# Four unread products in each late step of the second attention, and three banks for its last transposed scores

## The chip, the core and the metric

The program runs on one core of a Trainium2 chip. The core has a matrix engine (PE, with its weight loads shown apart as PEld), a vector engine (DVE), an activation engine (ACT), a general engine (POOL) and a queue engine (SP). The metric is the device time of one execution in microseconds (us). The kernel before took 633.9 us, the median of three runs (631.52 to 637.0).

## The reference, cut

`x` is eight sequences of 256 tokens with 128 features. It goes through two layers of attention and feed-forward, each with a residual and a layer norm. The change touches the third of these four stages, the softmax attention with 16 heads of 8 features:

```python
q, k, v = jnp.split(x @ W_qkv, 3, axis=-1)        # 16 heads of 8
q, k = _rope(q, k)
att = jnp.einsum('bhtd,bhsd->bhts', q, k) / math.sqrt(DH)
att = att + jnp.triu(jnp.full((T, T), -jnp.inf), 1)
w = jax.nn.softmax(att, axis=-1)
y = jnp.einsum('bhts,bhsd->bhtd', w, v)
x = _layernorm(x + y.transpose(0, 2, 1, 3).reshape(B, T, d) @ W_o)
```

Behind it stands a feed-forward part with eight experts of 256 hidden units, of which the two best are used (`silu(x W1) * (x W2)`, then `W3`, weighted by a gate).

## The kernel before

The kernel is one program of four stages: `attention0`, `feed_forward0`, `attention1` and `experts1`. Each engine has its own instruction list in an order written out by hand, and the engines are tied together by semaphores only.

`attention1` is one software pipeline over 8 x 16 = 128 heads (`NH`). Every engine runs the same loop, `for g in range(FIRST, LAST)`, from g = -23 to 141, and one step g does pieces of several heads:

- The scores of head g + 23 (`a_S`), from which DVE takes the row maxima (L1172). They end at step 104, so later steps have none.
- The transposed scores of head g (`a_ST`, L1330 and L1334: a 256-column and a 128-column product with 64 rows of weights). ACT takes their exponential into `f_w` (L1143), and POOL then zeroes what lies above the diagonal (L1096).
- Every fourth step, three steps behind a group of four heads, their product with V (L1357, 16 rows in the trace, into `a_YP`). ACT copies it (L1149), PE transposes it at lag 6 (L1366, into `a_MI`), and DVE divides by the sum (L1194, L1199).
- Once in 16 steps PE transposes the block's result (L1373, `a_TR`), ACT copies it (L1153), PE projects it (L1380, `a_PJ`), and DVE adds the residual (L1205) and normalises.
- The maxima of a block go to PE (L1344), ACT (L1138) and by a DMA (`a_q<-a_mT`) into the rows that the transposed scores read. For the last block PE transposes them at step 108, and step 112 waits for the DMA.

The last head is at step 127. Steps 128 to 141 hold the tail: at 129 a transpose and block 6's projection, at 130 the transposes for `experts1` (L927) and the last product with V, at 133 the last `a_MI` transpose, at 135 the last `a_TR`, at 138 the last projection. The other steps of the tail issue nothing on PE. `experts1` starts on PE (L59 to L61, the products `f_H`) when the last residual has been added.

The transposed scores alternate between the PSUM banks `ST[0]` and `ST[1]`. From step `ALONE` = 108 on, when no plain scores are left, they go round four banks: `ST[0]`, `ST[1]`, `S[0]`, `S[1]`. There a step waits for an exponential finished four heads before.

Before the pipeline is full, `score_pair` computes two heads' scores at a time and puts unread bf16 products of 256 columns behind them (L1276). Their inputs are `mask_b` and `ident_b`, and nothing reads what they write to `YP`.

Of the kernel before, what the change touches and what calls it, by code (L numbers as in the profile page):

```python
# [945 lines left out]
def attention1(nc, mem, dr):  # L946
# [8 lines left out]
    with ctx:  # L955
# [26 lines left out]
        S = [ctx.enter_context(nc.psum_tensor(f"a1_S{i}", [P, 512], F32)) for i in range(2)]  # L982
        ST = [ctx.enter_context(nc.psum_tensor(f"a1_ST{i}", [P, 512], F32)) for i in range(2)]
# [13 lines left out]
        st_ready, e_ready, p_ready = sem("st_ready"), sem("e_ready"), sem("p_ready")  # L997
# [22 lines left out]
        ALONE = 4 * ((NH - AHEAD + 5) // 4)  # L1020
# [2 lines left out]
            return (S + ST)[h % 4] if h < AHEAD else S[h % 2]  # L1023

        def st_bank(g):
            return (ST + S)[g % 4] if g >= ALONE else ST[g % 2]

        def prep_at(g, lag=0):
            for at, k in PREP.items():
# [14 lines left out]
        def head_at(g):  # L1044
            return g if 0 <= g < NH else None
# [64 lines left out]
        def _(act):  # L1110
            act.wait_ge(*before)
            for g in range(FIRST, LAST):
# [26 lines left out]
                if head_at(g) is not None:  # L1139
                    act.wait_ge(st_ready, g + 1)  # L1140
                    if g >= 8:
                        act.wait_ge(y_ready, (g - 8) // 4 + 1)
                    act.activation(PT[:, g % 8, :], st_bank(g)[:, 0:SW], ACT.Exp, scale=D1 ** -0.5).then_inc(e_ready, 1)  # L1143
# [90 lines left out]
        def _(pe):  # L1234
            pe.wait_ge(*before)
            def bank_free(uses, use):
                at = uses.index(use)
                if at == 0:
                    return
                k, b = uses[at - 1]  # L1240
                if k == "x":
                    pe.wait_ge(mem["xT_ready"], b + 1)
                elif k == "m":
                    pe.wait_ge(mT_ready, b + 1)
                elif k == "z":
                    pe.wait_ge(yT_ready, b + 1)
                elif k in "qk":
                    pe.wait_ge(mem["rb_ready"], 2 * b + "qk".index(k) + 1)
                elif k == "v":
                    pe.wait_ge(pj_read, b + 1)  # L1250
                else:
                    pe.wait_ge(res_ready, b + 1)
# [25 lines left out]
            for g in range(FIRST, LAST):  # L1278
# [33 lines left out]
                if head_at(g) is not None:  # L1312
                    b, hh = divmod(g, H1)
                    j, par = divmod(hh, 2)
                    if hh == 0:
                        pe.wait_ge(m_rows, 16 * (b + 1))
                    if ALONE <= g < ALONE + 4:
                        pe.wait_ge(e_ready, g - 1)
                        pe.wait_ge(max_done, NH)
                    elif g >= 2:  # L1320
                        pe.wait_ge(e_ready, g - 3 if g >= ALONE else g - 1)
                    else:
                        pe.wait_ge(max_done, AHEAD)
                    rows = slice(64 * par, 64 * par + 64)
                    qq, kk = q4[b % BUFS][rows, j * L:(j + 1) * L], k4[b % BUFS][rows, j * L:(j + 1) * L]
# [3 lines left out]
                if head_at(g) is not None:  # L1329
                    pe.matmul(st_bank(g)[:, 0:L], kk[:, 0:P], qq[:, 0:L], start=True, stop=True)  # L1330
                if h is not None:
                    pe.matmul(S[h % 2][:, L:SW], sq[:, 0:P], sk[:, 0:P], start=False, stop=False, skip_group_check=True)
                if head_at(g) is not None:
                    pe.matmul(st_bank(g)[:, L:SW], kk[:, P:L], qq[:, P:L], start=True, stop=True).then_inc(st_ready, 1)  # L1334
# [12 lines left out]
                if q is not None:  # L1347
# [5 lines left out]
                    for t in range(2):  # L1353
                        for i4 in range(4):
# [3 lines left out]
                                          start=(t == 0), stop=(t == 1), skip_group_check=True)  # L1358
# [17 lines left out]
                if b is not None:  # L1376
                    bank_free(PJ_USES, ("o", b))
                    pe.wait_ge(yT_ready, b + 1)
                    for t in range(2):
                        i = pe.matmul(PJ[:, t * D:(t + 1) * D], yT[:, t * P:(t + 1) * P], mem["a1_wo"][:, :], start=True, stop=True)  # L1380
                    i.then_inc(o_ready, 1)
        mem["x_done"], mem["before"] = (x_done, NB), (res_ready, NB)


# [232 lines left out]
def program(nc, dr, out):  # L1617
# [5 lines left out]
    with ctx, nc.Block() as block:  # L1623
# [29 lines left out]
        with ctx2:  # L1653
# [30 lines left out]
            def load_layer1(sp):  # L1684
# [10 lines left out]
                [(half("f1_w", k), half("f1_w_h", k), half("f1_w_l", k), in_f1, WC // 2)] for k in range(2)]  # L1695
            feed_forward0(nc, mem, dr)
            attention1(nc, mem, dr)
            experts1(nc, mem, dr, out)

# [69 lines left out]
```

## Time and profile before

| | us |
|---|---|
| median of three runs | 633.9 |
| lowest, highest | 631.52, 637.0 |
| profiled execution, its own time | 635.56 |
| its span (first to last instruction) | 633.7 |
| PE busy, DVE busy, ACT busy, POOL busy | 576.3, 404.8, 266.4, 226.7 |

The profile is one execution. A row of the timeline gives the start, the duration, the engine, the line, what is written from what, the shape, how many instructions were merged, and in brackets how long the engine was idle before and which instruction released it. PE's matmuls are pipelined, and the duration of one reaches past the start of the next. What one costs in a stream is therefore read from the distance of the starts. Columns of a windows row are busy times of the engines with instruction counts, then `PEclk`, the granted TensorE clock (1.00 is 2.4 GHz and 0.50 is 1.2 GHz), the share of DMA time and GB/s.

### The profile page before, as it was taken

The numbers are of one execution on the slowest core, as the hardware profiler recorded it, in microseconds if no ns is written. First come the engines' busy times: TensorE is split into PE (matmuls) and PEld (weight loads), VectorE is DVE, ScalarE is ACT, GpSimd is POOL, SyncE is SP. The second block draws the span as 40 slices with busy tenths as digits, with TensorE's granted clock in tenths as the row PEclk, the third lists the DMA queues.
The fourth block names the chain that finished last, engine by engine and source line by source line (L and its number), as shares of the span: only waits on it lengthen the run. The fifth ranks groups of instructions, "written<-read, shape, count | busy, mean of one in ns | idle before, by whom it ended". The sixth has DMA issues, their size and how long they took to land.

```text
span 633.7 us, 11896 instructions
## 1 busy us (share of the span) xinstructions
PE 576.3 (91%) x4428; PEld 447.1 (71%) x4428; DVE 404.8 (64%) x1057; ACT 266.4 (42%) x531; POOL 226.7 (36%) x327
## 2 busy tenths in 40 slices
PE   3899999999987799999789999999889999999994
PEld 3657667766756599899556666665558888888883
DVE  2477877787764733554657788877246666666655
ACT  3586755575630322220055555555632222222220
POOL 2264545554320535363735555554510000000000
PEclk9699999999978999999959999999869999999999
DMA  5953131223000600002221221220000000000000
GB/s 208 324 197 122 69 134 67 102 100 125 10 1 0 252 1 1 1 2 68 70 74 49 63 63 48 68 73 4 4 1 0 2 1 18 1 18 2 1 18 17
DMA packets 25352, 37.64 MB, mean 59 GB/s; under 512 B 3536, under 2 KB 15568, under 8 KB 24912
## 3 DMA queue, kind: packets, MB, share of 16 engines
q1 hardware_dynamic: 25296, 36.89, 17.5%
q8 instruction: 36, 0.59, 0.4%
q14 instruction: 20, 0.16, 0.1%
HBM read 10.01 MB, written 1.05 MB: 17 GB/s over the span
## 4 chain that ended last, share of the span: by engine, by line
PE 63%; DVE 18%; issue 8%; ACT 3%; POOL 3%; DMA 2%; SPq 2%; POOLq 0%; DVEq 0%; ACTq 0%
PE f_O L1611 7%; PE f_O L801 6%; PE f_H L59 5%; PE f_H L61 5%; PE f_H L60 5%; PE a_MI L485 5%; DVE a_UA L366 4%; PE a_S L1328 4%; PE a_Y L437 4%; PE a_YP L1357 3%; PE a_S L1336 3%; PE a_PJ L59 2%; DVE a_m L1172 2%; PE a_S L423 2%; DVE a_rr L357 2%
## 5 line engine op out<-in xcount | busy, mean ns | idle before, releaser
L226 POOL TENSOR_TENSOR a_Y<-a_Y 128x256 f32<-128x256 f32 x64 | 59.5, 933 | 97.0 <-ACT a_Y L265 97.0
L366 DVE SCALAR_TENSOR_TENSOR a_UA<-a_UA,a_mask 128x768 f32<-128x768 f32 x64 | 68.3, 1075 | 27.1 <-ACT a_UA L273 26.6
L1172 DVE TENSOR_REDUCE a_m<-a_S 128x3 f32<-128x384 f32 x117 | 63.7, 554 | 31.6 <-PE a_S L1336 26.5
L1479 ACT ACTIVATE f_sg<-f_H 128x512 f32<-128x512 f32 x64 | 38.2, 597 | 103.1 <-PE f_H L61 103.1
L1557 DVE TENSOR_TENSOR f_hid<-f_H,f_sg 128x512 f32<-128x512 f32 x64 | 44.3, 692 | 53.2 <-PE f_H L61 43.1
L273 ACT ACTIVATE a_UA<-a_S,a_one 128x768 f32<-128x768 f32 x64 | 57.6, 900 | 44.8 <-PE a_S L424 44.6
L1096 POOL TENSOR_SCALAR_AFFINE_SELECT f_w<-f_w 128x256 f32<-128x256 f32 x128 | 51.8, 407 | 67.9 <-ACT f_w L1143 67.7
L1143 ACT ACTIVATE f_w<-a_ST 128x384 f32<-128x384 f32 x118 | 56.9, 493 | 39.7 <-PE a_ST L1334 39.7
L1611 PEld LDWEIGHTS f_O<-f_w,f_hid 128*128 128x128 f32 x512 | 65.9, 191 | 8.1 <-issue 3.3
L1611 PE MATMUL f_O<-f_w,f_hid 128*128 128x128 f32 x512 | 67.8, 276 | 2.0 <-DVE f_acc L1535 2.0
L437 PE MATMUL a_Y<-a_UA,a_V 128*64 128x256 f32 (+1 forms) x512 | 58.4, 351 | 0.0
L801 PEld LDWEIGHTS f_O<-w,f_hid 128*128 128x128 f32 x384 | 48.4, 191 | 3.2
L801 PE MATMUL f_O<-w,f_hid 128*128 128x128 f32 x384 | 48.6, 275 | 0.0
L1328 PE MATMUL a_S<-a_k,a_q 64*128 64x256 f32 x105 | 41.4, 394 | 6.3 <-DVE a_m L1172 4.2
L1330 PE MATMUL a_ST<-a_q,a_k 64*128 64x256 f32 x118 | 45.7, 397 | 0.6 <-DMA a_q<-a_mT 0.4
L437 PEld LDWEIGHTS a_Y<-a_UA,a_V 128*64 128x64 f32 x512 | 32.2, 141 | 15.5 <-issue 1.7
L707 ACT ACTIVATE f_hid<-f_H,b 128x512 f32<-128x512 f32 x24 | 16.5, 687 | 57.0 <-PE f_H L61 57.0
L1328 PEld LDWEIGHTS a_S<-a_k,a_q 64*128 64x128 f32 x105 | 19.9, 190 | 24.3 <-DVE a_m L1172 12.6
L747 DVE TENSOR_SCALAR f_hid<-f_H,b 128x512 f32<-128x512 f32 x24 | 17.7, 748 | 28.5 <-PE f_H L61 28.5
L1459 POOL TENSOR_TENSOR f_rstd<-f_var,f_neghalf 128x4 f32<-128x4 f32 x4 | 4.0, 1007 | 86.6 <-DVE f_var L516 86.6
L485 PE MATMUL a_MI<-a_wog,a_YN 128*128 128x128 f32 x256 | 32.1, 286 | 1.9 <-DVE a_YN L343 1.9
L485 PEld LDWEIGHTS a_MI<-a_wog,a_YN 128*128 128x128 f32 x256 | 30.8, 201 | 3.0 <-DVE a_YN L343 3.0
(282 smaller groups left out, 1390.0 us busy)
## 6 DMA issues: line engine op xcount, KB each, us to landing
a_q<-a_c_h SPq DMA_DIRECT2D x16, 256.0 KB, 2.5
a_q<-a_c_l SPq DMA_DIRECT2D x16, 256.0 KB, 2.6
a_k<-a_c_h SPq DMA_DIRECT2D x16, 256.0 KB, 2.5
a_k<-a_c_l SPq DMA_DIRECT2D x16, 256.0 KB, 2.6
f_w<-in_f_w SPq DMA_DIRECT2D x1, 2048.0 KB, 8.8
a_q<-a_c_h SPq DMA_DIRECT2D x16, 128.0 KB
a_q<-a_c_l SPq DMA_DIRECT2D x16, 128.0 KB
a_k<-a_c_h SPq DMA_DIRECT2D x16, 128.0 KB
```

The source lines that it names most:

```text
L226: pool.tensor_tensor(Y2[:, v % 2, j, :], Y[:, v % 2, j, :], Y[:, v % 2, j, :], ALU.mult).then_inc(y2_ready, 1)
L273: act.activation(UA[:, j % 4, :, :], S[j % 2][:, :, 0:SW], ACT.Square, bias=one_col[:, 0:1], scale=0.25).then_inc(sq_done, 1)
L366: dve.scalar_tensor_tensor(UA[:, j % 4, :, :], UA[:, j % 4, :, :], 1.0, mask[:, None, :].to_broadcast([P, 2, SW]), ALU.add, ALU.mult).then ...
L437: i = pe.matmul(YP[j % 2][64 * par:64 * par + 64, t * P:L], V[:, v % 2, t, h * E0:(h + 1) * E0], UA[:, j % 4, par, cols], start=(t == 0), ...
L485: i = pe.matmul(MI[:, t * D:(t + 1) * D], YN[:, k, t * P:(t + 1) * P], w_og[:, k, :], start=(k == 0), stop=(k == NPAIR - 1))
L801: k = pe.matmul(O[i % 2][:, t * D:(t + 1) * D], hid[:, i % 2, c, t * P:(t + 1) * P], w2[:, c, :], start=(c == 0), stop=(c == NC - 1))
L1096: pool.affine_select(out=v, in_=v, compare_op=ALU.is_ge, fill=0.0, base=0, pattern=[[0, 2], [1, P]], channel_multiplier=-1).then_inc(p_rea ...
L1143: act.activation(PT[:, g % 8, :], st_bank(g)[:, 0:SW], ACT.Exp, scale=D1 ** -0.5).then_inc(e_ready, 1)
L1172: dve.tensor_reduce(m3[:, b % 2, h % H1, :], s_bank(h)[:, 0:SW].rearrange("p (a n) -> p a n", a=3), AX.X, ALU.max).then_inc(max_done, 1)
L1328: pe.matmul(S[h % 2][:, 0:L], sq[:, P:L], sk[:, 0:L], start=True, stop=False, skip_group_check=True)
L1330: pe.matmul(st_bank(g)[:, 0:L], kk[:, 0:P], qq[:, 0:L], start=True, stop=True)
L1611: k = pe.matmul(O[r % 2][:, t * D:(t + 1) * D], hid[:, r % 2, f, t * P:(t + 1) * P], w3[:, (r % NE1) * FC1 + f, :], start=(f == 0), stop=( ...
```

## The change

From step 108 on, each step of the PE list ends with four bf16 products of 256 columns. Their weights are `ident_b`, their moving operand is `mask_b`, and they write to bank `S[1]`, which nobody reads in this stage any more. There are 34 such steps, 108 to 141, so 136 products.

`S[1]` thereby leaves the round of the transposed scores, which now go `ST[0]`, `ST[1]`, `S[0]`. The step waits for the exponential three heads before instead of four, and the first three steps of the round (four before) wait for the predecessor's and for the last maximum.

```diff
         def st_bank(g):
-            return (ST + S)[g % 4] if g >= ALONE else ST[g % 2]
+            return (ST[0], ST[1], S[0])[(g - ALONE) % 3] if g >= ALONE else ST[g % 2]
...
-                    if ALONE <= g < ALONE + 4:
+                    if ALONE <= g < ALONE + 3:
                         pe.wait_ge(e_ready, g - 1)
                         pe.wait_ge(max_done, NH)
                     elif g >= 2:
-                        pe.wait_ge(e_ready, g - 3 if g >= ALONE else g - 1)
+                        pe.wait_ge(e_ready, g - 2 if g >= ALONE else g - 1)
...
                     i.then_inc(o_ready, 1)
+                if g >= ALONE:
+                    for _ in range(4):
+                        pe.matmul(S[1][:, 0:256], mem["ident_b"][:, :], mem["mask_b"][:, 0:256], start=True, stop=True)
```

First place, PE at steps 114 to 117, a period of four heads in the last block. A row is a line number, the operation, what it writes and reads, the shape and the count; the copies on ACT, DVE and POOL are not in this list. Before:

```order
L1330 MATMUL a_S<-a_q_3,a_k_3 128x256
L1334 MATMUL a_S<-a_q_3,a_k_3 128x128
L1357 MATMUL a_YP<-f_w,a_V 32x256 x4
L1357 MATMUL a_YP<-f_w,a_V 32x128 x4
L1330 MATMUL a_S<-a_q_3,a_k_3 128x256
L1334 MATMUL a_S<-a_q_3,a_k_3 128x128
L1330 MATMUL a_ST<-a_q_3,a_k_3 128x256
L1334 MATMUL a_ST<-a_q_3,a_k_3 128x128
L1330 MATMUL a_ST<-a_q_3,a_k_3 128x256
L1334 MATMUL a_ST<-a_q_3,a_k_3 128x128
L1366 MATMUL a_MI<-ident,w 128x128 x2
```

The same four steps after:

```order
L1384 MATMUL a_S<-mask_b,ident_b 128x256 x4
L1330 MATMUL a_ST<-a_q_3,a_k_3 128x256
L1334 MATMUL a_ST<-a_q_3,a_k_3 128x128
L1384 MATMUL a_S<-mask_b,ident_b 128x256 x4
L1330 MATMUL a_S<-a_q_3,a_k_3 128x256
L1334 MATMUL a_S<-a_q_3,a_k_3 128x128
L1384 MATMUL a_S<-mask_b,ident_b 128x256 x4
L1330 MATMUL a_ST<-a_q_3,a_k_3 128x256
L1334 MATMUL a_ST<-a_q_3,a_k_3 128x128
L1366 MATMUL a_MI<-ident,w 128x128 x2
L1384 MATMUL a_S<-mask_b,ident_b 128x256 x4
```

The second fence begins behind the product with V of step 114. Nothing has changed its place; four new products stand between any two heads that followed each other directly.

Second place, PE from step 129 to the start of `experts1`. Before:

```order
L1366 MATMUL a_MI<-ident,w 128x128 x2
L1380 MATMUL a_PJ<-a_wo,w 128x128 x2
L927 MATMUL a_S<-ident,X 128x128 x4
L1357 MATMUL a_YP<-f_w,a_V 32x256 x4
L1357 MATMUL a_YP<-f_w,a_V 32x128 x4
L1366 MATMUL a_MI<-ident,w 128x128 x2
L1373 MATMUL a_TR<-ident,w 128x128 x2
L1380 MATMUL a_PJ<-a_wo,w 128x128 x2
```

And after, from step 130 on:

```order
L927 MATMUL a_S<-ident,X 128x128 x4
L1357 MATMUL a_YP<-f_w,a_V 32x256 x4
L1357 MATMUL a_YP<-f_w,a_V 32x128 x4
L1384 MATMUL a_S<-mask_b,ident_b 128x256 x12
L1366 MATMUL a_MI<-ident,w 128x128 x2
L1384 MATMUL a_S<-mask_b,ident_b 128x256 x8
L1373 MATMUL a_TR<-ident,w 128x128 x2
L1384 MATMUL a_S<-mask_b,ident_b 128x256 x12
L1380 MATMUL a_PJ<-a_wo,w 128x128 x2
L1384 MATMUL a_S<-mask_b,ident_b 128x256 x16
```

The chain of the tail now has 12, 8, 12 and 16 of the new products behind its links, the last 16 ahead of the first product of `experts1`.

## Rows read from the trace of the kernel before

**Rows 1.** The page: granted TensorE clock in 40 slices of 15.8 us, in tenths.

```profile
PEclk9699999999978999999959999999869999999999
```

**Rows 2.** Windows: length, busy (count) of PE, PEld, DVE, ACT, POOL; PEclk, DMA, GB/s.

```profile
443.00:453.60 10.60, 8.69 (x93) 5.56 (x91) 3.62 (x19) 7.40 (x20) 5.68 (x15) 0.99 0.02 5
453.60:467.00 13.40, 11.61 (x77) 7.03 (x77) 4.03 (x18) 5.30 (x14) 4.03 (x10) 0.50 0.00 1
467.00:470.30 3.30, 1.54 (x8) 0.93 (x8) 1.00 (x5) 0.81 (x2) 0.00 (x0) 0.99 0.00 0
470.30:475.60 5.30, 5.26 (x21) 4.32 (x21) 2.75 (x9) 2.48 (x3) 0.79 (x3) 0.68 0.01 3
```

**Rows 3.** PE's timeline at full clock, steps 105 to 108.

```profile
441.21 0.44 PE L1366 MATMUL a_MI<-ident,w 128*128 128x128 f32 x2
441.58 0.38 PE L1330 MATMUL a_ST<-a_q,a_k 64*128 64x256 f32 x1
...
441.95 0.86 PE L1357 MATMUL a_YP<-f_w,a_V 128*32 128x256 f32 x16
442.74 0.39 PE L1330 MATMUL a_ST<-a_q,a_k 64*128 64x256 f32 x2
...
443.12 0.39 PE L1344 MATMUL a_TR<-ident,a_mx 128*32 128x128 f32 x2
```

**Rows 4.** PE's timeline at full clock, a projection and steps 114 to 117.

```profile
447.69 0.68 PE L1380 MATMUL a_PJ<-a_wo,w 128*128 128x128 f32 x4
448.30 0.38 PE L1330 MATMUL a_S<-a_q,a_k 64*128 64x256 f32 x1
...
449.46 0.38 PE L1330 MATMUL a_S<-a_q,a_k 64*128 64x256 f32 x1
449.47 0.38 PE L1330 MATMUL a_ST<-a_q,a_k 64*128 64x256 f32 x1
...
450.76 0.44 PE L1366 MATMUL a_MI<-ident,w 128*128 128x128 f32 x2 [0.62 <-ACT w L1149]
```

**Rows 5.** PE's timeline, the unread bf16 products at the stage's start.

```profile
299.70 1.25 PE L1276 MATMUL a_YP<-mask_b,ident_b 128*128 128x256 bf16 x10
300.89 0.38 PE L1269 MATMUL a_ST<-a_k,a_q 64*128 64x256 f32 x2
...
304.40 0.38 PE L1276 MATMUL a_YP<-mask_b,ident_b 128*128 128x256 bf16 x2
304.73 0.38 PE L1269 MATMUL a_ST<-a_k,a_q 64*128 64x256 f32 x2
```

**Rows 6.** PE's timeline, the tail and the start of the experts.

```profile
464.97 1.51 PE L1357 MATMUL a_YP<-f_w,a_V 128*32 128x256 f32 x16
466.99 0.46 PE L1366 MATMUL a_MI<-ident,w 128*128 128x128 f32 x2 [0.50 <-ACT w L1149]
468.16 0.41 PE L1373 MATMUL a_TR<-ident,w 128*128 128x128 f32 x2 [0.72 <-DVE w L1199]
469.14 0.68 PE L1380 MATMUL a_PJ<-a_wo,w 128*128 128x128 f32 x4 [0.56 <-ACT w L1153]
470.34 0.68 PE L59 MATMUL f_H<-a_xh,f_w_h 128*128 128x512 f32 x1 [0.52 <-DVE RES L1205]
...
474.78 0.95 PE L1581 MATMUL f_G<-f_wg,a_xT 128*128 128x8 f32 x8
475.59 0.48 PE L59 MATMUL f_H<-a_xh,f_w_h 128*128 128x512 f32 x1
...
476.14 0.39 PE L61 MATMUL f_H<-a_xl,f_w_h 128*128 128x512 f32 x1
476.37 0.39 PE L59 MATMUL f_H<-a_xh,f_w_h 128*128 128x512 f32 x1
```

**Rows 7.** ACT's timeline at the start of the experts.

```profile
471.95 1.28 ACT L1479 ACT_TABLE_LOAD   x1 [2.96 <-PE f_H L61]
473.25 0.60 ACT L1479 ACTIVATE f_sg<-f_H 128x512 f32<-128x512 f32 x1
```

## The prediction

> **What bounds the kernel now.** I read the page first for where PE's clock is low, then windows over the changed stretch, then PE's timeline in it, and last the rows of the unread products that the kernel already has at the start of this stage.
>
> The granted clock is at nine tenths or more in most slices. It dips in four places, and the last of them, in the two slices from 443 to 475 us, is the changed stretch [rows 1]. Step 108 ends its scores at 443.12, where PE turns to the maxima [rows 3], and the first product of the experts starts at 470.34 [rows 6]. So the changed steps take 27.2 us. The windows cut this into three [rows 2]. From 443.0 to 453.6 the clock is 0.99, and PE is busy 8.69 of 10.6 us. From 453.6 to 467.0 the clock is 0.50, which is 1.2 GHz, and PE is busy 11.61 of 13.4 us. From 467.0 to 470.3 it is full again, and PE is busy 1.54 of 3.3 us. PE therefore idles 1.9 + 1.8 + 1.8 = 5.5 us in the stretch and is at work for 21.7 us, of which 11.6 at half clock. ACT, DVE and POOL are busy for 13.5, 8.7 and 9.7 us of the 27.3. The waits that end last are PE's for copies by ACT [rows 4, 6]. The stretch is thus bound by PE with short waits for ACT, and the clock makes its second half dearer. Before the clock fell, PE was 82% busy by the window, and the wait of 0.62 us for ACT's copy stood once in four heads [rows 4]. The experts begin at half clock too: the mean from 470.3 to 475.6 is 0.68 [rows 2].
>
> **What the pieces cost on PE at full clock.** I take distances of starts. One head's transposed scores: 441.95 - 441.58 = 0.37 us. A pair of transposes: 441.58 - 441.21 = 0.37. The 16 products with V: 442.74 - 441.95 = 0.79 [rows 3]. A projection: 448.30 - 447.69 = 0.61 [rows 4]. Ten unread bf16 products and the entry into the next scores: 300.89 - 299.70 = 1.19. Two of them and the entry: 304.73 - 304.40 = 0.33 [rows 5]. The difference gives 0.86 / 8 = 0.108, say 0.109 for one, and 0.11 for the entry into a head's scores, whose own weights are not in place yet; I use 0.10 for it. A pair or a projection behind them I enter free.
>
> The Trainium skill, page "TensorE: Matmul & The Clock Gate", section "Back-to-back issue gap", gives 81 ns for one matmul in a stream of weight loads and matmuls at 128 columns and 131 ns at 512. An estimate between them is 98 ns at 256 columns, by which the 136 products would take 13.3 us instead of 14.8. The ten in [rows 5] have their own weight loads too and show 109 ns, so the row decides.
>
> **The sum, part by part.** *The 136 products:* 136 x 0.109 = 14.8 us, and 19 entries into the scores of heads 109 to 127 are 1.9, so 16.7 us of new PE work, all in PE's own order ahead of what counts.
>
> *What they do to the neighbours.* Two heads that follow each other directly, one in the upper and one in the lower 64 rows of weights, now start 0.01 us apart (449.46 and 449.47), and heads 115 to 117 are through at 450.76 - 0.62 = 450.14, 0.68 behind the first, instead of 3 x 0.37 = 1.11 [rows 4]. With full-height products between them that ends. It happens for 112/113 and three times for three heads: 0.37 + 3 x 0.43 = 1.7 us lost.
>
> *The stream after, added up in order from 443.12:* 19 heads x 0.37 = 7.0; seven `a_MI` pairs (steps 109, 113, ... 133) 2.6; six products with V (110 to 130) 4.7; the maxima 0.3; three `a_TR` pairs 1.1; three projections 1.8; the four transposes for the experts, of a projection's shape, 0.6. That is 18.1 us of old work, and with 16.7 it is 34.8 us.
>
> *Waits.* Does any remain? ACT needs for four heads four exponentials and a copy, about 1.9 us at its mean in the first window (7.40 us for 20 instructions [rows 2]), and the period is now 4 x 0.37 + 0.37 + 0.79 + 16 x 0.109 + 0.4 = 4.8 us. Each head comes 0.9 us or more after the last, so an exponential three heads back is long done and three banks cost nothing. If the new products were gone, the three heads in a row of [rows 4] could wait for one ACT instruction in each group of four, 0.37 us at most, 1.9 us in five groups. The longest waits in the tail are 0.50, 0.72, 0.56 and 0.52 us [rows 6], and 12, 8, 12 and 16 new products, 1.31, 0.87, 1.31 and 1.74 us, stand there. They cover them all and overshoot by 0.8, 0.15, 0.75 and 1.2. So the stretch is PE's stream without a gap: 34.8 against 27.2 us, +7.6. Read the other way: 16.7 added, 1.7 of pairing lost, 5.5 of idle filled, and the rest, 16.7 + 1.7 - 5.5 - 7.6 = 5.3, is what full clock saves of the 11.6 us at half clock. A stream of such pieces at half clock takes 1.6 to 1.9 times as long (the 16 products last 1.51 instead of 0.86 [rows 3, 6]), which gives 4.4 to 5.5.
>
> *The clock.* I take it to stay at 2.4 GHz. It fell where PE had gaps and its work was mostly half-height or 32 columns wide; in the new stream nearly no gap is left, and over 40% of it are products of all rows and columns. In the experts' stage, where PE has no gap, the clock is full [rows 1].
>
> *The experts' start.* Twelve `f_H` products and the gate scores last from 470.34 to 475.59, 5.25 us. At full clock one costs 476.37 - 476.14 = 0.23 and the gate scores 475.59 - 474.78 = 0.81 [rows 6], together 3.6. The thirteenth product waits for the first hidden tile: three products with their end 0.9, the table load 1.28, the activation 0.60 [rows 7] and a product on DVE of about 0.7 make 3.5. So it comes 1.6 us sooner after the start.
>
> Sum: +7.6 - 1.6 = **+6.0 us**. Behind it PE runs without a gap, so it all arrives at the end. Against the profiled execution that is 635.56 + 6.0 = 641.6. That execution was 1.7 us above the median, by which it would be 639.9. Which clock dips made up the 1.7 cannot be seen; a lighter dip in the changed stretch would have less to give back. I take **641.0 us**, 1.1% above the median. I call 1% what a measurement of this kernel can tell from no change, 6.3 us.
>
> **Bounds.** An entry may be free behind four products: -1.9. The page's 98 ns would bring -1.5. The clock may give 1 us more in the experts' start. Together the low end of this case is about 637. The high end has nothing given back in the experts' start and small waits behind entries: 643.5.
>
> **Rivals.**
> 1. *The products cost less than the sum says* (0.30). Either the entries are free or a median execution of before carries the full dip. Then the time is 637 to 640, slower by less than 1%. For it speaks that `a_MI` pairs take their weights under the products ahead; against it both differences in [rows 5].
> 2. *The clock falls all the same* (0.11). At half clock a product is about 0.21 us. If 13.4 us are again at half clock as in [rows 2], they do some 7 us of full-clock work, so the stretch is 6 us longer and the experts begin cold: 641.6 + 6 + 1.6 = 649; half as long a dip gives 645. The dip in [rows 2] began with PE 82% busy, so idle time alone doesn't explain it. The same page's section "A second HAM failure mode: psum-queue depth-cycling" says that PE's short idles between groups on cycling banks can make the clock oscillate. Three banks instead of four make such idles likelier, the added products rarer; no row of before shows the new mix.
> 3. *The products fit into PE's idle time and the time falls* (0.04). They would be free if PE idled 0.44 us in each step while waiting. It idles 5.5 us in 34 steps, 0.16 in each, so this decides only if the waits are nearly three times what the windows show. If all 16.7 us were hidden, the saved clock, 5.3 and 1.6, would give 635.56 - 6.9 = 628.7 and with the median's offset 627.
>
> The likeliest case, the whole sum, has 0.55, with its own range 639 to 643.5. The range that leaves out no more than two in ten is 636.8 to 645.5. Slower by over 1% is above 640.2: most of the first case (0.45) and rival 2 (0.11), 0.56. Within 1%: the rest of the first case, rival 1 and part of rival 3, 0.41. Faster: 0.03.
>
> **What would show it.** In the profile after, `PEclk` between 443 and 478 us is 1.00, not 0.50. The first `f_H` product starts at about 478. The four products stand 0.109 us apart with 0.2 us from the last to the next scores. The windows show PE idle for under 1 us there, and the waits for ACT's copies are gone. Heads no longer start in pairs. The thirteenth `f_H` product comes 3.6 us after the first. The prediction is wrong if the clock is at 0.5 in part of the stretch, if the fillers' spacing is not 0.109, or if the stretch lasts under 32 or over 37 us.

## The result, and the profile after

The changed kernel takes 640.94 us, the median of 14 executions, against 634.35 for the kernel before. The ratio is 1.0109, with a 95% interval of 1.0087 to 1.0132. One execution at 723.89 us is disturbed and is not in the ratio; the median without it is 640.81. The profiled execution took 639.98 us with a span of 638.2, and the profiled one of before 635.56 with 633.7.

The page of after shows the granted clock in tenths over 40 slices, as [rows 1] does for before.

```profile
PE 586.5 (92%) x4564; PEld 456.5 (72%) x4564; DVE 404.4 (63%) x1057; ACT 267.4 (42%) x531; POOL 226.4 (35%) x327
...
PEclk9799999999978999999859999999999999999999
```

The last of the four dips is gone. The windows of after, with the columns of [rows 2]:

```profile
443.00:453.60 10.60, 10.60 (x96) 7.15 (x93) 2.24 (x12) 5.67 (x15) 4.00 (x10) 1.00 0.02 5
453.60:467.00 13.40, 13.40 (x124) 8.95 (x123) 2.07 (x11) 5.86 (x14) 4.76 (x12) 1.00 0.01 2
467.00:478.00 11.00, 11.00 (x100) 9.19 (x99) 5.55 (x23) 3.44 (x8) 1.90 (x5) 1.00 0.01 1
```

The middle window of [rows 2] had PE busy 11.61 of 13.4 us at 0.50. Here PE is busy in every microsecond, at 1.00. Next PE's timeline of after, from the maxima's transposes on and then the tail (rows between are left out):

```profile
442.76 0.39 PE L1344 MATMUL a_TR<-ident,a_mx 128*32 128x128 f32 x2
442.99 0.60 PE L1384 MATMUL a_S<-mask_b,ident_b 128*128 128x256 bf16 x4
443.52 0.38 PE L1330 MATMUL a_ST<-a_q,a_k 64*128 64x256 f32 x1
...
443.89 0.44 PE L1366 MATMUL a_MI<-ident,w 128*128 128x128 f32 x2
444.17 0.60 PE L1384 MATMUL a_S<-mask_b,ident_b 128*128 128x256 bf16 x4
...
448.87 0.44 PE L1366 MATMUL a_MI<-ident,w 128*128 128x128 f32 x2
449.15 0.61 PE L1380 MATMUL a_PJ<-a_wo,w 128*128 128x128 f32 x4
449.59 0.60 PE L1384 MATMUL a_S<-mask_b,ident_b 128*128 128x256 bf16 x4
...
469.38 0.86 PE L1357 MATMUL a_YP<-f_w,a_V 128*32 128x256 f32 x16
470.17 1.48 PE L1384 MATMUL a_S<-mask_b,ident_b 128*128 128x256 bf16 x12
471.49 0.38 PE L1366 MATMUL a_MI<-ident,w 128*128 128x128 f32 x2
471.71 1.04 PE L1384 MATMUL a_S<-mask_b,ident_b 128*128 128x256 bf16 x8
472.59 0.41 PE L1373 MATMUL a_TR<-ident,w 128*128 128x128 f32 x2
...
474.59 1.91 PE L1384 MATMUL a_S<-mask_b,ident_b 128*128 128x256 bf16 x16
476.26 0.47 PE L59 MATMUL f_H<-a_xh,f_w_h 128*128 128x512 f32 x1
...
480.00 0.50 PE L59 MATMUL f_H<-a_xh,f_w_h 128*128 128x512 f32 x1
```

No row has a bracket, shown or left out, so no wait is left on PE. I cut each span into four pieces at the same three instructions: the maxima's transposes of step 108, the first `f_H` product and the thirteenth. The pieces are the prefix, the stretch, the experts' start and the rest. Before they are 443.12, 27.22, 5.25 and 158.1 us, after 442.76, 33.50, 3.74 and 158.2. So the profiled difference of 4.5 us is -0.4 + 6.3 - 1.5 + 0.1. The medians differ by 6.6 us, and the experiments had to find the other 2.

### The profile page after: what moved, and what is told of

Same layout as the page of the kernel before. It is cut to its first block, busy times and chain, and to the rows that moved or that the text cites. A ratio compares the mean times of both kernels' runs of the same rounds, so it can differ in the third digit from the quotient of the medians.

```text
span 638.2 us, 12167 instructions
## 1 busy us (share of the span) xinstructions
PE 586.5 (92%) x4564; PEld 456.5 (72%) x4564; DVE 404.4 (63%) x1057; ACT 267.4 (42%) x531; POOL 226.4 (35%) x327
## 4 chain that ended last, share of the span: by engine, by line
PE 65%; DVE 18%; issue 8%; ACT 3%; POOL 3%; DMA 2%; SPq 2%; POOLq 0%; DVEq 0%; ACTq 0%
PE f_O L1614 7%; PE f_O L801 6%; PE f_H L59 5%; PE f_H L61 5%; PE f_H L60 5%; PE a_MI L485 5%; DVE a_UA L366 4%; PE a_S L1328 4%; PE a_Y L437 4%; PE a_YP L1357 3%; PE a_S L1384 3%; PE a_S L1336 3%; PE a_PJ L59 2%; DVE a_m L1172 2%; PE a_S L423 2%
## 5 line engine op out<-in xcount | busy, mean ns | idle before, releaser
L1143 ACT ACTIVATE f_w<-a_ST 128x384 f32<-128x384 f32 x122 | 59.3, 492 | 49.8 <-PE a_ST L1334 49.8
L1330 PE MATMUL a_ST<-a_q,a_k 64*128 64x256 f32 x122 | 48.0, 397 | 0.0
```

## The experiments

All are made from the changed kernel, unless said otherwise. The added products are read by nobody, so taking some away or adding some leaves the result untouched. Ratios are to the kernel before in the same session; its medians there were 635.07 (three banks alone, one, two, no tail), 633.56 (64 columns, only in the waits, and the repeats of two and of no tail) and 634.5 (eight, tail only, and the repeats of before and after). An execution that was taken only for its profile has no ratio.

**Three banks alone.**

```diff
-                if g >= ALONE:
-                    for _ in range(4):
-                        pe.matmul(S[1][:, 0:256], mem["ident_b"][:, :], mem["mask_b"][:, 0:256], start=True, stop=True)
```

> Undone: the four added products of each step are left out, the round of three banks and its waits stay (bank S[1] lies idle). Theory (the products alone cost the time, three banks cost nothing): within 0.4 us of before, about 634 us, with the clock at 0.50 for about 13 us between 443 and 475 us as in the kernel before. Rival (three banks make PE wait for exponentials): up to 0.37 us in each of five groups of four heads, so up to 636.3 us, and PE's waits in the stretch name ACT's exponential (L1143).

It took 634.05 us, ratio 0.9984 (0.9956 to 1.0012). The pieces are 443.73, 27.21, 5.26 and 158.1 us, within 0.01 us of before's stretch, and the middle window's clock is 0.52. The banks alone cost nothing and bring nothing, so the products make the difference. No run has the products with four banks, which are then all in use; in the full change PE has no wait that a fourth bank could take away.

**One, two and eight products in each step.** The only edit is the 4 in `range(4)`.

> One added product in each step, 34 in all. Theory as for two: 33.5 - 11.1 = 22.4 us of PE stream plus about 3 us of waits, if the clock holds at 1.00: about 634 us. Rival (the clock falls when the added work is this small): a dip like the one before, about 5 us of loss and the experts' start cold, 638 us. The granted clock between 443 and 475 us tells which.

> Two added products in each step instead of four, 68 in all. Theory (each costs 0.109 us of PE's time in the stream, and two are enough to keep the clock at 2.4 GHz): the stretch from step 108 to the experts falls from 33.5 us by 7.4 to 26.1, and about 1.5 us of waits for ACT's copies come back, so about 635 us. Rival (two do not hold the clock): some 10 us at 0.50, 5 us more, 639 to 641 us.

> Eight added products in each step instead of four, 272 in all. Theory (each costs its 0.109 us on the path and buys nothing once the clock is full): 136 x 0.109 = 14.8 us more than the full change, about 655.8 us, and a stretch of 48.3 us. Rival (part of a product's cost is hidden by weight loads): under 12 us more, under 653 us.

| products in a step | median us | ratio (95%) | stretch us | start us |
|---|---|---|---|---|
| 1 | 632.37 | 0.9957 (0.9937 to 0.9978) | 25.43 | 3.79 |
| 2 | 634.81 | 1.0012 (0.9986 to 1.0038) | 27.49 | 3.76 |
| 4 | 640.94 | 1.0109 (1.0087 to 1.0132) | 33.50 | 3.74 |
| 8 | 654.76 | 1.0330 (1.0286 to 1.0373) | 48.02 | 3.74 |

From four to eight the stretch grows by 14.52 us for 136 products, 0.107 each, and the median by 13.8. From two to four it grows by 6.0 for 68, 0.088 each, since two leave 0.31 us of wait ahead of one `a_MI` pair and 0.61 ahead of the last `a_TR`. All four profiles have the clock at 1.00 from 443 to 480 us. One product in each step holds it as well as four in the profiled execution, and makes the kernel 0.4% faster than before in its session. The forecasts of 25.4, 27.6 and 48.3 us for the stretches of one, two and eight were all within 0.3 us.

**Four products of 64 columns.**

```diff
-                        pe.matmul(S[1][:, 0:256], mem["ident_b"][:, :], mem["mask_b"][:, 0:256], start=True, stop=True)
+                        pe.matmul(S[1][:, 0:64], mem["ident_b"][:, :], mem["mask_b"][:, 0:64], start=True, stop=True)
```

> Four added products in each step as in the full change, but of 64 columns instead of 256. Theory (PE's stream time is what each costs): with 27 ns of columns each, and at most the 98 ns of a weight load, the 136 cost 3.6 to 13.3 us instead of 14.8, so 630 to 639 us if the clock holds. Rival (the clock answers to columns, not to the number of products): with a quarter of the columns the clock falls to 0.50 between 443 and 475 us and the time is 5 us higher than the spacing in the trace alone explains.

It took 632.66 us, ratio 0.9984 (0.9965 to 1.0003), with a stretch of 25.59 and a start of 3.78 us at clock 1.00. PE's timeline ahead of the experts, and behind it the weight load of the first `f_H`:

```profile
468.13 0.63 PE L1384 MATMUL a_S<-mask_b,ident_b 128*128 128x64 bf16 x16
468.81 0.50 PE L59 MATMUL f_H<-a_xh,f_w_h 128*128 128x512 f32 x1
...
468.81 0.19 PEld L59 LDWEIGHTS f_H<-a_xh,f_w_h 128*128 128x128 f32 x1 [0.17 <-DVE RES L1205]
```

The distance to `f_H` is not the price here, since `f_H` waits for the last residual. The sixteen records span 0.63 us and a single one lasts 0.193, so they start (0.63 - 0.193) / 15 = 0.029 us apart. Sixteen of 256 columns span 1.91, and one lasts 0.273, which gives 0.109. At 2.4 GHz the columns alone are 0.027 and 0.107 us, so in a row of such products the cost is the columns. A quarter of the columns held the clock in the profiled execution too, so the rival didn't show. With the same number of columns as one full product in each step it also has the same stretch, to 0.2 us.

**Products in steps 108 to 127 only**, twice, the second time for its profile.

```diff
-                if g >= ALONE:
+                if ALONE <= g < NH:
```

> The four added products only in steps 108 to 127, 80 in all; the tail of steps 128 to 141 has none. Theory: 56 products of 0.109 us go, 6.1 us, and the tail's waits of about 2.3 us come back, so 3.8 us less than the full change, about 637 us, if the clock is not lost in the tail. If it is lost there (at 0.50 when the experts begin), 1.6 to 3 us come back and the time is 639 to 640 us.

> The kernel with the added products in steps 108 to 127 only, once more, for a second profile. Its 7 executions had a median of 642.36 us while the profiled one took 638.56. Theory (without products in the tail the clock falls there or at the experts' start in most executions): this profile, if near 642, has a stretch below 0.9 granted clock between 468 and 490 us. Rival (the extra cold time lies in the stages before 443 us, which are the same in all kernels): the dip is in 0 to 40, 160 to 200 or 300 to 340 us.

The first took 642.36 us, ratio 1.0117 (1.0082 to 1.0151), which is not less than the full change. In its profile (638.56 us) the pieces are 443.39, 31.46, 3.77 and 158.2: the stretch is only 2.0 us shorter than the full change's, not 3.8. The second took 638.01 us, with pieces 440.06, 31.58, 6.42 and 158.1. Here the early stages were quick and the experts' start slow. Its windows and PE's timeline show why:

```profile
468.00:470.00 2.00, 0.45 (x3) 0.20 (x2) 1.01 (x5) 0.77 (x2) 0.13 (x1) 1.00 0.00 0
470.00:472.00 2.00, 1.16 (x5) 0.89 (x6) 0.80 (x3) 0.18 (x1) 0.00 (x0) 0.69 0.00 0
472.00:474.00 2.00, 2.00 (x6) 1.54 (x6) 1.12 (x6) 0.63 (x1) 0.80 (x3) 0.50 0.00 0
...
467.60 0.44 PE L1366 MATMUL a_MI<-ident,w 128*128 128x128 f32 x2 [0.51 <-ACT w L1149]
469.35 0.41 PE L1373 MATMUL a_TR<-ident,w 128*128 128x128 f32 x2 [1.31 <-DVE w L1199]
470.33 0.80 PE L1380 MATMUL a_PJ<-a_wo,w 128*128 128x128 f32 x4 [0.57 <-ACT w L1153]
471.64 0.80 PE L59 MATMUL f_H<-a_xh,f_w_h 128*128 128x512 f32 x1 [0.52 <-DVE RES L1205]
```

PE idles in the empty tail, the clock falls from 2.4 to 1.2 GHz, and the experts begin cold, which costs 2.6 us. In the first profile the clock stayed full and nothing was lost. So the tail's products cost 2 us in the stretch and protect 2.6 us in some executions. I expected such a loss as the second possibility, with 639 to 640 us, and the median is above that. The tail's waits were also longer than I took them: 1.31 us ahead of the last `a_TR`, where [rows 6] shows 0.72 behind a slower half-clock chain. Six of the seven executions took 641.3 to 643.4 us at mean clocks of 0.956 to 0.963, and neither profile (0.965 and 0.967) is of that kind, so what they lose isn't shown.

**Two products in each step, once more.**

> The kernel with two added products in each step, once more, for a second profile. Its executions ran from 631.6 to 638.2 us at mean clocks of 0.972 to 0.953. Theory (two do not always hold the clock): an execution above 634 us shows clock below 1.00 between 443 and 490 us. Rival (the spread comes from the earlier stages): 1.00 from 443 to 600 us and lower clock before 443.

It took 635.89 us against 631.62 in the first profile. The pieces are 444.63, 27.51, 3.76 and 158.2 us, the first time 440.39, 27.49, 3.76 and 158.2. The stretch is equal to 0.02 us and the prefix differs by 4.2. Its clock from 0 to 40 us is 0.87 instead of 0.91, and from 300 to 340 us 0.74 instead of 0.79. Between these two executions the rival held: they differ by dips ahead of the change, where all kernels have the same code. Of the 14 profiles the prefixes run from 440.06 to 444.63. That doesn't reach the kernel's four slowest executions, 637.2 to 638.2 us at mean clocks of 0.953 to 0.963. They would need a prefix of about 446 to 447 us, and no profile is of that kind. Whether two products always hold the clock is therefore open.

**Before and after, once more.**

> The kernel before, once more, for a second profile. In the profiles of before and after, the stretch and the experts' start differ by 6.3 - 1.5 = 4.8 us, while the medians differ by 6.6. Theory (the dip that the stretch of before has differs from execution to execution, and the profiled one was a deep one): here the stretch from the maxima's transposes to the first f_H is shorter than 27.2 us, with fewer than 13 us at half clock. Rival (the dip is the same each time, and the 1.8 us are differences in the stages ahead of 443 us): 27.2 us again, with the position of the maxima's transposes differing.

> The full change, once more, for a second profile. Theory (a full PE stream holds the clock in each execution): 33.5 us for the stretch and 3.7 for the experts' start at clock 1.00 again, and what differs from 639.98 us lies ahead of step 108. Rival (the clock sometimes falls in it too): a window below 1.00 between 443 and 480 us, and a longer stretch.

The kernel before took 633.19 us this time, with pieces 443.82, **23.95**, 5.44 and 158.2 us. Its windows, with the columns of [rows 2]:

```profile
443.80:453.60 9.80, 8.51 (x92) 5.51 (x88) 3.52 (x18) 6.70 (x18) 5.40 (x13) 1.00 0.02 5
453.60:464.40 10.80, 7.32 (x80) 4.57 (x78) 4.13 (x20) 6.54 (x16) 4.32 (x10) 1.00 0.00 1
464.40:472.00 7.60, 6.09 (x17) 4.60 (x18) 2.74 (x11) 2.35 (x4) 0.79 (x3) 0.55 0.01 2
```

The dip of 13.4 us in [rows 2] isn't there. The clock stays full up to 464 us, although PE is busy for only 7.32 of 10.80 us, and falls in the tail. What PE did ahead of the dip doesn't tell the two apart. In the 10.5 us from the maxima's transposes on it was busy 8.59 us in both profiles of before and in the one with three banks alone, which has the dip, and 8.58 with the products in the tail only, which has none. After, repeated, took 641.07 us, with pieces 443.82, 33.50, 3.74 and 158.2 us. Its stretch and start are the same to 0.01 us.

So before shows two kinds of execution in this stretch, 27.2 + 5.3 and 24.0 + 5.4 us, and after only one in its two profiles, 33.5 + 3.7. The change costs 4.8 us against the first and 7.8 against the second. The 6.6 us between the medians lie in the middle. The 60 other executions of before fit this: 21 had a mean clock of 0.955 or 0.956, like the profile with the dip, and took 634.2 to 636.2 us, and 27 had 0.957 to 0.961, like the one without, and took 632.1 to 634.6. The other 12 lie outside both groups, and the stretches of all 60 aren't on record.

**Products in the tail only.**

```diff
-                if g >= ALONE:
+                if g >= NH:
```

> The four added products only in steps 128 to 141, 56 in all; steps 108 to 127 have none and three banks. Theory (products in the tail overshoot its waits but cannot undo the fall of the clock at about 453 us, which comes before them): the stretch is about 27.2 us, plus 2 to 3 us of overshoot, less 1.5 at the experts' start where the clock is back: 634 to 637 us. Rival (the tail's products are what holds the clock): no window at 0.50 between 453 and 467 us and under 633 us.

It took 636.41 us, ratio 1.0014 (0.9985 to 1.0044), and its ten executions fall into two groups, four from 631.5 to 632.4 us at a mean clock of 0.964 to 0.968 and six from 636.4 to 637.6 at 0.951 to 0.956. The profile is one of the first group: 442.58, 25.23, 3.73 and 158.3 us. Its middle window:

```profile
453.60:467.00 13.40, 12.46 (x130) 9.45 (x131) 5.16 (x23) 5.68 (x14) 3.75 (x9) 1.00 0.00 1
```

Neither theory foresaw two groups. The second has no profile. That its 4.5 us are the dip at 453 us is an inference from the two profiles of before and from the mean clocks, which fit some 15 us more at half speed (0.012 of 636 us, twice). If it is right, the tail's products don't reliably prevent that dip.

**Products only in the waits.** Here the products move to where PE waits, and 46 are left. No product stands between the scores of two heads, so heads pair up again.

```diff
+                    if g >= ALONE + 4:
+                        unread(5)
                     pe.wait_ge(yq_ready, q + 1)
...
+                    if b == NB - 1:
+                        unread(8)
                     bank_free(TR_USES, ("z", b))
...
+                    if b == NB - 1:
+                        unread(4)
                     bank_free(PJ_USES, ("o", b))
...
-                if g >= ALONE:
-                    for _ in range(4):
-                        pe.matmul(S[1][:, 0:256], mem["ident_b"][:, :], mem["mask_b"][:, 0:256], start=True, stop=True)
+                if g == LAST - 1:
+                    unread(4)
```

`unread(n)` issues n of the products of the full change.

> The added products stand only where PE waits: five ahead of each transpose of a_MI from step 113 on (six places), eight ahead of the last a_TR, four ahead of the last projection and four ahead of the experts; 46 in all, none between two heads' scores. Theory (products in a wait cost nothing, heads start in pairs again, and the clock holds): the stretch is 18.1 - 1.7 = 16.4 us of old work and about 5.5 of waits, 22 us, and the experts begin at full clock: about 628 to 630 us. Rival (evenly spread products are what holds the clock): the dip comes back and the time is 634 us or more.

It took 630.28 us, ratio 0.9937 (0.9914 to 0.996), the fastest of all. The pieces are 443.10, 23.43, 3.77 and 158.2 us. PE's timeline over one period of four heads, to be held against [rows 4]:

```profile
452.52 0.38 PE L1334 MATMUL a_ST<-a_q,a_k 64*128 64x256 f32 x1
...
452.79 0.33 PE L1334 MATMUL a_ST<-a_q,a_k 64*128 64x256 f32 x1
452.96 0.22 PE L1338 MATMUL a_ST<-a_q,a_k 64*128 64x128 f32 x1
453.12 0.72 PE L1280 MATMUL a_S<-mask_b,ident_b 128*128 128x256 bf16 x5
453.81 0.44 PE L1372 MATMUL a_MI<-ident,w 128*128 128x128 f32 x2
...
456.63 0.44 PE L1372 MATMUL a_MI<-ident,w 128*128 128x128 f32 x2
```

The five products fill the wait of 0.62 us, and the period, 456.63 - 453.81, is 2.82 us, as it was at full clock before, from the `a_MI` pair at 450.76 to the next one at 453.58. The windows show 1.00 from 443 us to the experts, and all six of its executions lie within 1.0 us of each other. Of the two theories, the first held, though the stretch is 1.4 us longer than the 22 forecast. Against before without the dip, the stretch gains 0.5 us and the experts' start 1.7; against before with it, 3.8 and 1.5.

**How it all adds up.** A prefix of 443.2 us (about the middle of the 14 profiles), the rest of 158.2 and 1.8 us outside the span (639.98 - 638.2) are the same for all. With each kernel's own stretch and start:

| kernel | 603.2 + stretch + start | measured median |
|---|---|---|
| before, with the dip / without | 635.7 / 632.6 | 633.6 to 635.1 |
| four each | 640.4 | 640.94 |
| two each | 634.5 | 634.81 |
| one each | 632.4 | 632.37 |
| eight each | 655.0 | 654.76 |
| 64 columns | 632.6 | 632.66 |
| only in the waits | 630.4 | 630.28 |
| tail only, as profiled | 632.2 | 631.5 to 632.4, its first group |
| no tail, warm / cold start | 638.4 / 641.2 | 642.36 |

Only the last is off, by 1.2 us above its worse case, for the executions that no profile shows.

## Why the prediction was right, point by point

**The total.** 641.0 was forecast and 640.94 measured; the chance of 0.56 for more than 1% slower was on the right side, but 1% lies inside the interval of 0.9% to 1.3%. The mechanism and the signs of both terms were right. That the total came within 0.1 us is luck: two terms were off and met in the middle.

**Each product costs 0.109 us on PE's path.** Right. Twelve take 471.49 - 470.17 = 1.32 us, and eight instead of four give 0.107 each. The estimate of 98 ns, worked out from the figures of the Trainium skill, page "TensorE: Matmul & The Clock Gate", section "Back-to-back issue gap", was too low here. The entry into a head's scores is there too: 443.52 - 442.99 = 0.53 for four, 0.09 above 4 x 0.109.

**No wait remains and the stretch is PE's own stream.** Right; PE is busy throughout. The list of waits had left one out: the longest of the stretch, 0.86 us ahead of the `a_MI` pair at 462.63, is not in [rows 6]. Eight new products stand there and cover it too.

**The stretch of 34.8 us.** Too long by 1.3. The term that was mis-sized is the price of the neighbours. I took 0.37 us for a pair of transposes and 0.61 for a projection, whatever stands next to them. In the new stream a pair with the products behind it takes 444.17 - 443.89 = 0.28 and a projection 449.59 - 449.15 = 0.44. The ten pairs take 2.74 us together instead of 3.7, and the three projections (0.44, 0.52 and 0.45) 1.41 instead of 1.8.

**The clock stays full.** Right in both profiles of after. The rival of a clock that falls all the same didn't come in any of the seven profiles with products in every step. For the other executions there is only a mean clock.

**The experts' start, -1.6 us.** Measured -1.5 (5.25 to 3.74).

**The baseline.** The sum was made against a profiled execution with the dip, which the text allowed for only as "a lighter dip in the changed stretch". Its size was off. In the second profile the dip was missing but for its end, and the stretch was 3.3 us shorter, where the sum let full clock save 5.3. At full clock PE gets through its work sooner and waits more: it was busy for only 7.32 of 10.80 us. The own times of the first two profiles differ by 4.4 us and the medians by 6.6. Of these 2.2 us, 1.2 are that the profile of before lies above its median, as one with the dip would, and 1.0 that the profile of after lies below its own. The latter is chance from outside the changed part, as far as the two equal profiles of after show. The -1.3 above hid most of it.

**Products hidden in waits, the rival on the other side.** Wrong for this change, and right as a mechanism. Where products stand in the waits and only there, the period of four heads stays at 2.82 us, and the kernel gets faster by 0.6%.

## What to carry to other kernels

Unread products that keep the matrix engine's clock up are free only inside waits that the engine has anyway. Put them ahead of the waiting instruction, as many as the wait holds, and not between products that overlap each other. Start with the smallest dose: one a step held the clock in its profile here, and more only cost time. Where a stretch has a clock dip, profile before more than once, since the dip may be there in one execution and not in the next, and a change that removes it is worth only its average.

## What the runs showed of the hardware

- Whether the clock falls isn't decided by the code alone. The kernel before had the same instructions in the same order in both profiles. From 453.6 us on it was at 0.50 for 13.4 us in one and at 1.00 for 10.8 us in the other, after PE had been busy for 8.59 of 10.5 us in both. What decides is open.
- Unread 64-column products, each with its own weight load, started 0.029 us apart, and 256-column ones 0.109. The record of such a load lasts 0.095 to 0.100 us, so it does not set the distance.
- A pair of f32 transposes took 0.36 or 0.37 us between f32 products of 64 rows of weights (441.58 - 441.21), and 0.27 or 0.28 with a bf16 product behind it. The type behind it isn't all: ahead of the f32 projection the pair took 449.15 - 448.87 = 0.28 once and 467.89 - 467.53 = 0.36 the other time. What decides is open.
- Two heads' scores with 64 rows of weights start 0.01 us apart when they follow each other directly [rows 4]. With four products of 128 rows between them they start 0.9 us apart: 0.37 for a head, 0.44 for the four and 0.1 for the entry. With the products in the waits alone they pair again.
